# Twelve fused layers on eight cores: the last expert layer in plain fp32, its choice finished on the core's own tokens, and a quarter of an earlier layer's late down products plain

### Which function is being tuned?

```python
def _L3_ffn_ref(x, gate_w, w1, w2):          # 8 experts, 128 -> 512 -> 128
    n, t, d = x.shape
    k = int(EXPERT_CAPACITY * t / e)         # 2.0 * 1024 / 8 = 256 tokens for each expert
    probs = softmax(einsum('ntd,ed->nte', x, gate_w), axis=-1)
    g, m = top_k(probs.transpose(0, 2, 1), k)   # each expert chooses its 256 tokens
    xin = x[batch_idx, m]
    h = einsum('nekf,efd->nekd', gelu(einsum('nekd,edf->nekf', xin, w1), approximate=False), w2)
    return zeros((n, t, d)).at[batch_idx, m].add(g[..., None] * h)

x = x + 0.5 * _L3_ffn_ref(_layernorm(x), ...)    # first choice layer
x = x + _L3_attn_ref(_layernorm(x), ...)
x = x + 0.5 * _L3_ffn_ref(_layernorm(x), ...)    # last layer
```

### What was edited?

In the last layer all products are plain fp32: the high and low parts of weights, tokens and hidden values are gone, with the ScalarE, VectorE and GpSimd work that made them. The copies ahead of the search are shared: VectorE copies the first half of the trial rows, ScalarE the second. VectorE picks its own 256 columns of the probabilities during the first four rounds, and after the search settles the choice on these columns; only the count and the order still run over 1,024. The sums of the rounds stand at TensorE steps 0, 1, 2, 4, 5, 6, 8, 9 instead of 0 to 7, and the weights are turned and all experts weighed after the last product. In the first choice layer, the last of the four down chunks of experts 4 to 7 is plain. Unchanged lines are mostly left out here.

```diff
@@ -92,9 +92,9 @@
     def __init__(self, engine, sem, start=0):
...
-    def done(self, instruction):
+    def done(self, instruction, steps=1):
         instruction.then_inc(self.sem, 1)
-        self.n = self.n + 1
+        self.n = self.n + steps
         self.engine.wait_ge(self.sem, self.n)
@@ -384,7 +384,7 @@
...
-def router_programs(chip, st, mode, wr, descending, search, logits_bank=6, turned_bank=6):
+def router_programs(chip, st, mode, wr, descending, search, logits_bank=6, turned_bank=6, share_of_core=None):
@@ -427,6 +427,10 @@
...
         room = st.sb("room", [B * E, 1])
+        if share_of_core is not None:
+            rows_own, above_own, equal_own, order_own = (st.sb(n, [B * E, OWN]) for n in (
+                "rows_own", "above_own", "equal_own", "order_own"))
+            rows_steps, order_steps, comb_late = st.sem("rows_steps"), st.sem("order_steps"), st.sem("comb_late")
         compared, summed, search_steps = st.sem("compared"), st.sem("summed"), st.sem("search_steps")
...
@@ -445,6 +449,8 @@
     def on_tensor_turn(pe):
...
         for j in range(J):
+            if j == J // 2 and share_of_core is not None:
+                pe.wait_ge(comb_late, 1)
             turn = nc_t(pe, turned[:, j // 4, j % 4 * P:(j % 4 + 1) * P],
...
@@ -458,6 +464,7 @@
...
+    PROB_STEPS = 4
     CAP = T * 2 // E
...
@@ -500,6 +507,37 @@
...
+    def pick_part(dve, out, whole, q, steps):
...
+        picked = Chain(dve, steps, q)
+        own_part, cols = share_of_core[0:B * E, q:q + 1], whole[:, q * OWN:(q + 1) * OWN]
+        if q == 0:
+            picked.done(dve.tensor_scalar(out, cols, own_part, None, ALU.mult))
+        else:
+            picked.done(dve.scalar_tensor_tensor(out, cols, own_part, out, ALU.mult, ALU.add))
...
+    def pick_rows(dve, q):
+        pick_part(dve, rows_own[:, :], all_rows[0:B * E, :], q, rows_steps)
...
+    def keep_own(dve, weights_picked, picked):
...
+        least, count_own, own_rows = low[0:B * E, :].bitcast(F32), count[0:B * E, :], all_rows[0:B * E, :]
+        step = Chain(dve, search_steps, START_STEPS + ROUND_STEPS * ROUNDS)
+        dve.tensor_scalar(above, own_rows, least, None, ALU.is_gt, ALU.add, accum_out=count_own).then_inc(search_steps, 1)
+        step.done(dve.tensor_scalar(equal[:, :], own_rows, least, None, ALU.is_equal), 2)
+        dve.tensor_scalar(room[:, :], count_own, -1.0, float(CAP), ALU.mult, ALU.add).then_inc(search_steps, 1)
+        step.done(dve.tensor_tensor_scan(order[:, :], ones[0:B * E, :].to_broadcast([B * E, T]), equal[:, :], 0.0,
+                                         ALU.mult, ALU.add), 2)
+        dve.tensor_scalar(above_own[:, :], rows_own[:, :], least, None, ALU.is_gt).then_inc(search_steps, 1)
+        dve.tensor_scalar(equal_own[:, :], rows_own[:, :], least, None, ALU.is_equal).then_inc(search_steps, 1)
+        for q in range(SHARES):
+            pick_part(dve, order_own[:, :], order[:, :], q, order_steps)
+        dve.wait_ge(search_steps, START_STEPS + ROUND_STEPS * ROUNDS + 6)
+        step = Chain(dve, search_steps, START_STEPS + ROUND_STEPS * ROUNDS + 6)
+        step.done(dve.scalar_tensor_tensor(equal_own[:, :], order_own[:, :], room[:, 0:1], equal_own[:, :], ALU.is_le, ALU.mult))
+        step.done(dve.tensor_tensor(above_own[:, :], above_own[:, :], equal_own[:, :], ALU.add))
+        dve.tensor_tensor(weights_picked, rows_own[:, :], above_own[:, :], ALU.mult).then_inc(picked, 1)
...
     CHOSEN = 4 + (7 if mode == "sum" else 6)
...
@@ -515,15 +553,19 @@
     def all_trial_rows(dve):
-        for b in range(B):
-            copy = dve.tensor_copy(comb[:, :, :, b, :], prob[:, b * J:(b + 1) * J, :].unsqueeze(2).to_broadcast(
-                [P, J, TRIAL_COUNT, E]))
-        copy.then_inc(comb_ready, 1)
-        for h in range(2):
+        copied = J if share_of_core is None else J // 2
+        dve.tensor_copy(comb[:, 0:copied, :, 0, :], prob[:, 0:copied, :].unsqueeze(2).to_broadcast(
+            [P, copied, TRIAL_COUNT, E])).then_inc(comb_ready, 1)
+        for h in range(2 if share_of_core is None else 1):
             dve.wait_ge(comb_turned, h + 1)
-            copy = dve.tensor_copy(all_rows[:, h * GROUP:(h + 1) * GROUP], turned[:, h, :])
-            copy.then_inc(comb_copied, 1)
+            dve.tensor_copy(all_rows[:, h * GROUP:(h + 1) * GROUP], turned[:, h, :]).then_inc(comb_copied, 1)
         dve.wait_ge(comb_copied, 2)
...
+    def last_trial_rows(act):
+        act.wait_ge(own, PROB_STEPS)
+        act.copy(comb[:, J // 2:, :, 0, :], prob[:, J // 2:, :].unsqueeze(2).to_broadcast([P, J // 2, TRIAL_COUNT, E])).then_inc(comb_late, 1)
+        act.wait_ge(comb_turned, 2)
+        act.copy(all_rows[:, GROUP:], turned[:, 1, :]).then_inc(comb_copied, 1)
...
@@ -580,7 +622,8 @@
...
     return (on_sync, on_tensor_logits, on_tensor_turn, (on_scalar, on_scalar_again), on_vector), (
-        start_search, open_round, sum_round, close_round, keep_best), (combT, comb_copied)
+        start_search, open_round, sum_round, close_round, keep_best if share_of_core is None else (
+            last_trial_rows, pick_rows, keep_own)), (combT, comb_copied)
...
@@ -898,7 +941,7 @@
...
         parted = [st.sb(f"parted_{part}", [P, HB, GROUP], F32R) for part in PARTS]
-        w_down = [[st.sb(f"w_down{i}_{part}", [P, NC, D], F32R) for part in PARTS] for i in range(E - PARTED)]
+        w_down = [[st.sb(f"w_down{i}_{part}", [P, NC - 1, D], F32R) for part in PARTS] for i in range(E - PARTED)]
         stash = st.sb("stash", [P, STASHED, GROUP])
...
@@ -937,6 +980,12 @@
         def down_bank(step):
...
+        def is_parted(k):
+            return k >= FIRST_PARTED and k % NC < NC - 1
...
+        def parted_until(k):
+            return sum(is_parted(i) for i in range(k + 1))
...
         def down_rounded_at(j):
...
@@ -980,16 +1029,16 @@
...
                         pe.wait_ge(scaled_done, step - 1)
-                if k < FIRST_PARTED:
+                if not is_parted(k):
                     pe.wait_ge(hidden_done, k + 1)
...
                         pe.wait_ge(down_split, e - PARTED + 1)
-                    pe.wait_ge(parted_done, k - FIRST_PARTED + 1)
+                    pe.wait_ge(parted_done, parted_until(k))
                     split_product(pe, down_bank(step), [w[:, c, :] for w in w_down[e - PARTED]],
-                                  [h[:, k % HB, :] for h in parted], first=(c == 0), last=(c == NC - 1)).then_inc(down_done, 1)
+                                  [h[:, k % HB, :] for h in parted], first=(c == 0), last=False).then_inc(down_done, 1)
...
@@ -1018,7 +1067,7 @@
             def round_down(e):
                 wait_matrices(act, chip, e, all_in)
-                act.copy(w_down[e - PARTED][0][:, :, :], raw_down[:, e, :, :]).then_inc(down_high, 1)
+                act.copy(w_down[e - PARTED][0][:, :, :], raw_down[:, e, 0:NC - 1, :]).then_inc(down_high, 1)
...
@@ -1031,7 +1080,7 @@
...
                     act.activation(hidden[:, j % HB, :], up_bank(j), ACT.Gelu).then_inc(hidden_done, 1)
-                if FIRST_PARTED <= j < CHUNKS:
+                if is_parted(j) and j < CHUNKS:
                     high_of_hidden(j)
...
@@ -1080,8 +1129,8 @@
...
             for j in range(FIRST_PARTED, CHUNKS + AHEAD):
-                if j < CHUNKS:
-                    dve.wait_ge(high_done, j - FIRST_PARTED + 1)
+                if is_parted(j) and j < CHUNKS:
+                    dve.wait_ge(high_done, parted_until(j))
                     dve.tensor_tensor(parted[1][:, j % HB, :], hidden[:, j % HB, :], parted[0][:, j % HB, :].bitcast(F32),
...
@@ -1096,7 +1145,7 @@
             def low_down(e):
                 pool.wait_ge(down_high, e - PARTED + 1)
-                pool.tensor_tensor(w_down[e - PARTED][1][:, :, :], raw_down[:, e, :, :],
+                pool.tensor_tensor(w_down[e - PARTED][1][:, :, :], raw_down[:, e, 0:NC - 1, :],
                                    w_down[e - PARTED][0][:, :, :].bitcast(F32), ALU.subtract).then_inc(down_split, 1)
...
@@ -1398,14 +1447,10 @@
...
         raw_down = st.sb("raw_down", [P, E, NC, D])
-        w_up = [[st.sb(f"w_up{p}_{part}", [P, hidden_dim], F32R) for part in PARTS] for p in range(RING)]
-        w_down = [[st.sb(f"w_down{p}_{part}", [P, NC, D], F32R) for part in PARTS] for p in range(RING)]
         xn_own = st.sb("xn_own", [P, OWN])
-        xn_parts = [st.sb(f"xn_own_{part}", [P, OWN], F32R) for part in PARTS]
         x_picked = st.sb("x_picked", [P, SHARES, OWN_TILES * D])
         x_own = st.sb("x_own", [P, OWN_TILES, D])
-        full = st.sb("full", [P, 2, HC * OWN])
-        hidden = [st.sb(f"hidden_{part}", [P, HB, HC * OWN], F32R) for part in PARTS]
+        hidden = st.sb("hidden", [P, HB, HC * OWN])
         stash = st.sb("stash", [P, E, OWN])
...
@@ -1422,29 +1467,25 @@
...
         (_, route_logits, route_turn, route_scalar, route_vector), (
-            start_search, open_round, sum_round, close_round, keep_best), (combT, comb_copied) = router_programs(
```

(124 more changed lines are left out.)

### What did one profiled run look like?

The page is one execution under the profiler, slowest core; times in us unless marked ns, Lnnn a source line. Parts: engine busy times, 40 slices in busy tenths (PEclk is TensorE's granted clock), DMA queues, the critical chain, the costliest instruction groups (busy, mean ns, idle before and its releaser), DMA issues. The chain is left out here.

```text
span 1283.6 us, 19680 instructions; the slowest of 8 cores (1273.5 to 1283.6 us)
## 1 busy us (share of the span) xinstructions
PE 1124.7 (88%) x6942; PEld 867.6 (68%) x6942; DVE 850.6 (66%) x1817; ACT 680.8 (53%) x1378; POOL 353.5 (28%) x336
## 2 busy tenths in 40 slices
PE   6768999977879999799799999799799889999766
PEld 2444788835657888577577777677566668899665
DVE  1773789869977897658544343558666977555388
ACT  3415666569976666564553233364557688211264
POOL 0201245330003452227222121227215433100063
PEclk9887999979989999899798989799799989999878
DMA  1103700030027000340400000340404010000030
GB/s 36 51 18 98 232 1 1 1 91 2 2 68 230 34 1 1 97 135 1 133 10 3 3 3 2 99 133 1 134 1 133 3 72 1 2 1 2 16 119 4
DMA packets 34798, 63.26 MB, mean 49 GB/s; under 512 B 6590, under 2 KB 16802, under 8 KB 34380
## 3 DMA queue, kind: packets, MB, share of 16 engines
q1 hardware_dynamic: 34702, 62.02, 16.4%
HBM read 61.45 MB, written 0.56 MB: 48 GB/s over the span
## 5 line engine op out<-in xcount | busy, mean ns | idle before, releaser
L1651 PE MATMUL banks<-moe_a_xn_high,moe_a_w_up_high 128*128 128x512 f32 x256 | 121.4, 474 | 0.0
L1652 PE MATMUL banks<-moe_a_xn_low,moe_a_w_up_high 128*128 128x512 f32 x256 | 102.6, 401 | 0.0
L1653 PE MATMUL banks<-moe_a_xn_high,moe_a_w_up_low 128*128 128x512 f32 x256 | 102.3, 399 | 0.0
L1651 PE MATMUL banks<-moe_b_xn_high,moe_b_w_up_high 128*128 128x512 f32 x192 | 82.8, 431 | 1.7 <-DVE moe_b_xn_low L1334 1.1
L1652 PE MATMUL banks<-moe_b_xn_low,moe_b_w_up_high 128*128 128x512 f32 x192 | 76.3, 397 | 0.0
L1653 PE MATMUL banks<-moe_b_xn_high,moe_b_w_up_low 128*128 128x512 f32 x192 | 76.2, 397 | 0.0
L319 POOL TENSOR_SCALAR norm_xn<-x_residual,norm_rstd,norm_shift 128x128 f32<-128x128 f32 x8 | 4.0, 507 | 259.4 <-DVE norm_shift L294 259.4
L324 PE MATMUL banks<-ident,norm_xn 128*128 128x128 f32 x96 | 28.5, 427 | 46.1 <-ACT norm_xn L228 31.2
L2129 ACT ACTIVATE window_expd<-window_biased,window_low 128x256 f32<-128x256 f32 (+1 forms) x128 | 62.5, 508 | 3.0 <-DVE window_low L2172 3.0
L1651 PEld LDWEIGHTS banks<-moe_a_xn_high,moe_a_w_up_high 128*128 128x128 f32 x256 | 49.8, 195 | 19.9 <-issue 10.6
L1652 PEld LDWEIGHTS banks<-moe_a_xn_low,moe_a_w_up_high 128*128 128x128 f32 x256 | 49.8, 194 | 19.5 <-issue 10.8
(11 more groups left out here) (560 smaller groups left out, 3357.9 us busy)
## 6 DMA issues: line engine op xcount, KB each, us to landing
moe_a_weight<-weights_by_expert SPq DMA_DIRECT2D x24, 512.0 KB, 9.8
moe_b_weight<-weights_by_expert SPq DMA_DIRECT2D x16, 512.0 KB, 10.1
moe_a_raw_up<-in_moe_up SPq DMA_DIRECT2D x2, 1024.0 KB, 11.0
moe_a_raw_down<-in_moe_down SPq DMA_DIRECT2D x2, 1024.0 KB, 13.0
window_slope<-in_win_slope SPq DMA_DIRECT2D x1, 2048.0 KB, 9.9
moe_b_raw_up<-in_moe_up SPq DMA_DIRECT2D x2, 1024.0 KB, 11.8
moe_b_raw_down<-in_moe_down SPq DMA_DIRECT2D x2, 1024.0 KB, 13.8
moe_a_raw_up<-in_moe_up SPq DMA_DIRECT2D x3, 512.0 KB, 7.4
```

The lines of the kernel that those rows point to most:

```text
L1651: pe.matmul(out, w_high, x_high, start=first, stop=False)
L1652: pe.matmul(out, w_high, x_low, start=False, stop=False)
L1653: return pe.matmul(out, w_low, x_high, start=False, stop=last)
```

### How long did it take before?

| what | value |
|---|---|
| time, median of 2 | 1285.91 us (1285.73 to 1286.08) |
| profiled execution | 1285.7 us; span of its slowest core 1283.6 us |
| cores | 1273.5 to 1283.6 us, granted TensorE clock 0.92 of full |
| busy share of the span | TensorE 88%, VectorE 66%, ScalarE 53%, GpSimd 28% |
| first choice layer, its 64 Gelus | 918.5 to 1019.1 us, the last 32 from 969.7 |
| last layer | logits from 1219.1, search from 1228.75, last weighing ends at 1281.3 us |
| last layer, VectorE low parts of hidden | 16, 11.9 us, mean 750 ns |
| last layer, VectorE comparisons over 1,024 columns | 8, 10.2 us, mean 1279 ns |
| last layer, end of the choice (five operations on 8x1024) | 743 to 2308 ns each |
| last layer, GpSimd low parts of the weights | 16, 25.5 us |
| last layer, ScalarE roundings | 33, 20.1 us |

### What happened to the run time?

The kernel now needs 1.3% less time.

The changed kernel took 1270.92 us (median), the kernel before 1287.33 us in the same comparison. The ratio is 0.9872, with a 95% interval of 0.9856 to 0.9889: 1.3% faster, 14 to 19 us.

The account below looks back on a forecast made before the run. VectorE was taken to pace the last layer before, TensorE's steps its end after. 13 us less there and 2 us less in the first choice layer made 15 us less: 1271 us, between 1264 and 1279.

Parts of the forecast that it names:

- Who sets the end of the last layer: Last layer, after the search: VectorE's remaining choice takes about 10 us, but TensorE's six to seven steps and turns last until about 1262.5.
- a step at full clock: TensorE in the last layer: four plain 256-column products take 1.71 us, against 3.4 us at the half clock.
- the rest of the choice: Last layer, VectorE's work after the search rounds: about 10 us.
- the weights and weighings: End of the last layer: weights and sixteen weighings of 0.28 us add 5.5 us, ending at 1268 instead of 1281.3.
- The eight rounds: Search in the last layer: eight rounds at 2.6 us plus two additions, 2 us and 1.6 us, ending near 1251.
- slow first steps: Start of the last layer's search: TensorE at the half clock until about 1234 adds 2 us.
- a round with two steps between its sums: Last layer's search: rounds where two TensorE steps lie between sums add 1.6 us in all.
- The rival, TensorE held at the half clock throughout: Last layer: sixteen steps of 3.4 us end near 1282, weighing follows, kernel takes 1289 us; no separate chance given.
- the search start at 1227: Last layer: the first search round starts at about 1227 us instead of 1228.75.
- The first choice layer: Its late half, 49.4 us for 32 chunks, loses eight of VectorE's 32 low parts (36.1 us); 2 us gained.
- TensorE's floor: First choice layer, late half: 24 chunks of 1.40 us plus 8 of 1.56 us make 46 us.
- rounds of up to 3.7 us: Last layer's search before: an undisturbed round takes 2.6 us; GpSimd's subtractions go along with rounds up to 3.7 us.

### Why was the prediction right, and which of its steps missed?

**The total was right: 1271 us forecast, 1270.9 measured. It was the sum of a step that was too large and one that was too small.** Forecast were 13 us for the last layer and 2 for the first choice layer; measured, as medians over the cores, 11.9 and 3.4.

**Who sets the end of the last layer: right.** The forecast said that TensorE, with plain products of 1.71 us a step, would finish after VectorE had the weights and would so set the end. On core 0 of the changed kernel (timeline) the weights are picked at 1250.4, and TensorE turns the last product at 1253.4:

```profile
1250.02 0.41 DVE L539 TENSOR_TENSOR moe_b_weights_picked<-moe_b_rows_own,moe_b_above_own 8x256 f32<-8x256 f32 x1
...
1253.40 0.44 PE L324 MATMUL banks<-ident,moe_b_stash 128*128 128x128 f32 x2 [0.24 <-ACT moe_b_stash L1575]
...
1254.30 4.23 DVE L1609 SCALAR_TENSOR_TENSOR moe_b_x_own<-banks,moe_b_half_weights,moe_b_x_own 128x128 f32<-128x128 f32 x16
```

Most terms held: a step at full clock took 1.73 us (two times 0.86), the rest of the choice 8.1 against 10, the weights and weighings 4.8 against 5.5. The eight rounds took 23.6 us (21.0 from the first to the last trial, and 2.6) against 24, but by two terms that missed and made up for each other. The 2 us for slow first steps did not come: the first three rounds took about 2.67 us each on seven of the cores; only on core 5, where the clock stayed at half until about 1233, did they take 1.4 us more in all. And a round with two steps between its sums takes 3.9 us instead of 2.6, so the two of them cost 2.6 us, not 1.6. From the attention's last statistics to the end of the last weighing the forecast had 56.8 us, and it is 55.6 on core 0. The rival, TensorE held at the half clock throughout, did not come about: the mean clock of the changed last layer is 0.86, and on core 0 it is 1.00 from the second round to the end of the search.

**The length before was taken from one core that was late.** The slowest core of the profile before spent 69.8 us in the last layer, the other seven 67.0 to 67.4; it reached its first trial 17.6 us after the attention, they after 15.6 to 16.2. The forecast let the search start at 1227 instead of 1228.75, which is 15.8 us after the attention on that core. That is the distance measured, but it is no gain: the median is 15.7 us before and 15.8 after. All that was taken away ahead of the first trial, the shared and halved copies among it, gained nothing.

**The first choice layer: the mechanism right, the size off.** The forecast was that eight plain chunks would spare VectorE eight low parts, cost TensorE a little, and gain 2 us. The layer gained 3.4 us: 100.9 us before, 97.5 in the changed kernel, and 101.1 with that layer alone put back. By the forecast's own measure (from the first rounding of a hidden value to the last Gelu) its late half fell from 49.4 us to 46.2 (from Gelu to Gelu 50.1 and 46.9), close to the 46 us that it gave as TensorE's floor; it had left 1.4 us above the floor for waits. The waits have not vanished. TensorE's idle time just before the split down products (groups of 965 to 1022 us) is 3.8 us before and 1.7 us after. But the floor was set a little high: in the steady part a group of four chunks takes 5.67 us from start to start (core 0), where the forecast counted 5.76 (three of 1.40 and one of 1.56). In the kernel before four chunks took 5.81 us there, at VectorE's pace: for every two chunks it has a low part of 1.78 us, one of 0.68 and a scaling of 0.68, and these groups of three start 2.9 us apart. A wait on core 0 before, where GpSimd's addition runs beside the low parts:

```profile
992.80 2.38 DVE L1085 TENSOR_TENSOR moe_a_parted_low<-moe_a_hidden,moe_a_parted_high 128x512 fp32r<-128x512 f32 x2
992.96 1.68 POOL L1107 TENSOR_TENSOR y_features<-y_features,moe_a_scaled 128x512 f32<-128x512 f32 x1 [0.63 <-DVE moe_a_scaled L1059]
...
995.24 0.19 PEld L1651 LDWEIGHTS banks<-moe_a_parted_high,moe_a_w_down_high 128*128 128x128 f32 x1 [0.43 <-DVE moe_a_parted_low L1085]
```

Two low parts, 0.68 us each alone, take 2.38 us, and TensorE waits 0.43 us for the second. With eight of them fewer TensorE waits less.

**The main cause in the last layer is one that the forecast named only in passing.** GpSimd's subtractions stretched VectorE's operations beside them. The forecast said that rounds of up to 3.7 us go along with these subtractions, but in its sum it listed VectorE's low parts, GpSimd's subtractions, shorter copies and a narrower end of the choice together, and gave none of them a share. The runs did. With only GpSimd's sixteen subtractions left out of the kernel before, its last layer fell from 67.2 to 58.0 us; with sixteen subtractions whose results nobody reads put in their place, it was 67.5 again, and the same sixteen in the changed kernel raised 55.3 to 61.5. So 9.2 of the 11.9 us could be had from the subtractions alone: they stretched VectorE, whose work in that layer took 56.3 us with them and 47.8 without. What the rest of the change adds on top is 2.7 us net, a gain and a loss: against the kernel before without subtractions the changed one is 4.6 us shorter after the last trial and 2.3 us longer in the search (21.0 us against 18.7), where two rounds take 3.9 us because TensorE has two plain steps before their sums. The narrow end of the choice adds nothing in the changed kernel: with all 1,024 columns the last layer took 55.1 us.

The rows show the stretch. The end of the choice, core 0 of the kernel before:

```profile
1258.40 2.24 POOL L1475 TENSOR_TENSOR moe_b_w_up_low<-moe_b_raw_up,moe_b_w_up_high 128x512 fp32r<-128x512 f32 x1
1259.55 1.64 DVE L1584 TENSOR_TENSOR moe_b_hidden_low<-moe_b_full,moe_b_hidden_high 128x512 fp32r<-128x512 f32 x1
1260.61 1.72 POOL L1476 TENSOR_TENSOR moe_b_w_down_low<-moe_b_raw_down,moe_b_w_down_high 128x512 fp32r<-128x512 f32 x1
1261.11 2.28 DVE L500 TENSOR_TENSOR moe_b_above_all<-moe_b_above_all,moe_b_equal 8x1024 f32<-8x1024 f32 x1
1263.43 1.21 DVE L501 TENSOR_TENSOR moe_b_combT<-moe_b_all_rows,moe_b_above_all 8x1024 f32<-8x1024 f32 x1
```

and without the subtractions (core 3):

```profile
1264.18 0.69 DVE L1577 TENSOR_TENSOR moe_b_hidden_low<-moe_b_full,moe_b_hidden_high 128x512 fp32r<-128x512 f32 x1
1264.79 1.20 DVE L500 TENSOR_TENSOR moe_b_above_all<-moe_b_above_all,moe_b_equal 8x1024 f32<-8x1024 f32 x1
1266.03 1.21 DVE L501 TENSOR_TENSOR moe_b_combT<-moe_b_all_rows,moe_b_above_all 8x1024 f32<-8x1024 f32 x1
```

The same two kinds of operation take 1.64 and 2.28 us beside GpSimd, and 0.69 and 1.20 us without it. The last one before, after GpSimd had finished, is back at 1.21. Summed by operation over the layer (medians over the cores), nearly all of the difference is in six of them, all with two inputs in SBUF, the on-chip memory: the update of the search value takes 3.8 us with the subtractions and 1.3 without, the low parts of hidden 13.0 and 10.9, the one-column trials 2.6 and 1.3, and at the end of the choice the order, the ties and one mask are 0.8 to 1.1 us apart each. The Trainium skill, "SBUF — State Buffer", section "Who interferes with whom", says that a VectorE instruction with two SBUF inputs contends with a GpSimd instruction that reads SBUF, and that one with at most one SBUF input outside the 2-port modes does not. This case's traces agree: the low parts, the masks and even the one-column trial stretch, while the eight comparisons of a tensor with one scalar a row stay at a mean of 1279 ns in the kernels with and without subtractions.

TensorE's clock is not the cause, although its mean in the layer rose from 0.75 to 0.88 on four of the eight cores when the subtractions left. On another core it was 0.74 without them, and the layer took 57.8 us there, against 57.4 to 58.1 on those four; none of the eight took more than 59.4 us, and none of the kernel before less than 67.0.

What stays open: the low parts of the hidden values were not priced alone: the run meant for it, with split products and the narrow end in the changed kernel, took 73.3 us, where ScalarE rounded the second expert's matrices 5 us later, behind the shared copies. Nor was the 4.6 us after the last trial divided between the plain products, the missing low parts and the weighing at the end.

### What carries over to other kernels?

When VectorE bounds a stretch, look for operations of one group whose lengths differ, and see what GpSimd runs beside the long ones: taking work from GpSimd can be worth more than taking it from VectorE. Once another engine sets the end, shortening the old bound further (here 1,024 columns to 256) gives nothing. And read a stage's length on all cores before forecasting from it: the core that the page shows is the slowest, and may owe that to a delay the change does not touch.

### What was not expected of the hardware?

GpSimd's subtraction of 128x512, 1.27 us alone, added up to about 1 us to a VectorE operation with two tensors in SBUF beside it, whatever its size: 0.16 us became 1.19 (one column), 0.69 became 1.64 (512 columns), 1.20 became 2.28 (1,024 columns); sixteen subtractions cost VectorE 8.5 us in all, without any semaphore between the two, so that the waits view shows nothing of it. In the profile it is not idle time but busy time: VectorE's operations look longer. It goes the other way as well: on the slowest core of the kernel before, a subtraction of GpSimd that started together with a low part of 0.68 us took 1.84 us, and the sixteen have a mean of 1.6 us. The delay of a single core by about 2 us at the start of a stage (17.6 us instead of 15.7 to the first trial before, 18.3 instead of 15.8 on one core after) came in both kernels.
